# Two steps of VectorE's row exchanged in the opening stretch of an eight-core transformer kernel

## Chip, cores and metric

One Trainium2 chip, all 8 cores, one launch. Each core computes one half of the tokens of one of four sequences, with no traffic between cores. The metric is the device time in microseconds (us) of the slowest core.

## The reference, cut to what matters

```python
x = x + LN(attn(LN(x)))          # the "mlp" half: eigenstate mixer, gate, silu MLP
x = x + LN(ffn(LN(x)))           # the "ffn" half: dequantised silu MLP
# inside attn:
xn   = LN(x) * n1_g + n1_b
beta = xn @ in_proj_w.T                          # 64 complex channels
c[t] = sum over s <= t of decay**(t-s) * exp(1j*frequency*(t-s)) * beta[s]
out  = couple(c) @ out_proj_w.T
x    = x + sigmoid(xn @ gate_w.T + gate_b) * out
x    = x + silu(LN2(x) @ w1.T + b1) @ w2.T + b2
```

x is (4, 2048, 256). The odd cores hold the second 1024 tokens of a sequence and need, as their starting state of the sum over s, what the first 1024 tokens leave behind. They get it by a weighted sum over those earlier tokens ("the past", 1024 x 256 values). The even cores run the same program on a past of zeros.

## The kernel before

A core's 1024 tokens are four groups of 256. The order of work on each engine is written by hand: the rows LOADS, TENSOR, SCALAR, VECTOR and POOL (L302 to L349) list steps as name:number, and each engine's program is its row run from left to right. An engine does nothing out of this order: a step that waits for a semaphore holds up all that stands behind it.

The opening stretch, up to about 30 us, makes the starting state:

- SP issues the loads in the order of LOADS (L302). The past comes in two halves of 512 KB; the second is issued behind the three small copies `gate_three` (L386), which wait for GpSimd's `split_gate_row`. Behind it stand, among others, the MLP's first weights (`wup_raw`), the last group of x, `coup` and `wout`, and the MLP's second weights (`wdown_raw`).
- VectorE makes a table of powers and angles. `spiral` (L1147 to L1152) writes the table of the first 256 positions, `spiral_T`.
- VectorE's `turn_by_chunk` (L1155 to L1165) makes three 128x128 matrices, `turn_map`, which carry that table on to the next three chunks of 256 positions: two tiny products (`turn_c`, `turn_s`, L1157 and L1158), three TENSOR_SCALAR on 128x128 (L1161) and three SCALAR_TENSOR_TENSOR on 128x128 (L1164). It needs the powers, cosines and sines and the load `const`.
- VectorE's `past_stats` (L1167 to L1173) takes the mean and variance of two row tiles of the past's second half; number 0 the first two, number 1 the other two. It waits for that half's load.
- `x_mean:1` (L1219, its instruction at L1095) makes the shift with which ScalarE normalises the second group of x (`norm_x:1`). `past_variance:0` (L1181, L1182) turns the first half's sums of squares, made by ScalarE, into variances; `past_variance:1` does so for the second half's statistics.
- GpSimd's `past_factor` (L443) turns variances into 1/sqrt.
- TensorE's `turn_spiral:0` to `:3` (L697, L699) transposes the table and applies the three `turn_map`; ScalarE's `scale_spiral` (L837) scales each of the four results by the factors; TensorE's `past_sum:0` to `:3` (L711) multiplies them with the past's rows, with `spiral_total` (L720) between the first two; `couple` (L741) follows in TensorE's row and waits for the loads `coup` and `wout`; then `turn_x:1`, `state_of_offset` (L727, L728) and `state` (L733, L734), which waits for VectorE's `past_dots` (L1201).
- With the state, VectorE runs the first scan (L1266), and the gate, MLP and FFN of the four groups follow.

The steps that the change touches, as they are written:

```python
# turn_by_chunk, step 0, then the products of step 0 (k = 0) and step 1 (k = 1, 2)
nc.vector.tensor_tensor(turn_c, chunk_powers, cos_t[:, C:C + NCH - 1], ALU.mult)
link(nc.vector.tensor_tensor(turn_s, chunk_powers, sin_t[:, C:C + NCH - 1], ALU.mult))
dve.wait_ge(const_in, 16)
for k in range(NCH - 1):
    last = nc.vector.tensor_scalar(turn_part[k], swap, turn_s[:, k:k + 1], -1.0, ALU.mult, ALU.mult)
link(last)
for k in ((0,), range(1, NCH - 1))[step]:
    nc.vector.scalar_tensor_tensor(out=turn_map[k], in0=ident, scalar=turn_c[:, k:k + 1],
                                   in1=turn_part[k], op0=ALU.mult, op1=ALU.add).then_inc(turn_made, 1)
# past_stats
dve.wait_ge(past_loaded[1], 16)
for t in (2 * k, 2 * k + 1):
    last = nc.vector.bn_stats(st_p[1].raw[:, t, :], past[:, HALF + t, :])
```

Of the kernel before, what the change touches and what calls it, by code (L numbers as in the profile page):

```python
# [27 lines left out]
def build(nc, D, K2, M, TOKENS):  # L28
# [41 lines left out]
    with ExitStack() as ctx:  # L70
# [50 lines left out]
        spiral = [spiral_tab[:, c * C:(c + 1) * C] for c in range(NCH)]  # L121
# [171 lines left out]
        def in_order(text):  # L293
# [28 lines left out]
            scale_z:0 activate:29 activate:30 activate:31 scale_z:1 scale_z:2""")  # L322
        VECTOR = in_order("""
            split_frequency:0 angles:0 x_variance:0 angles:1 powers:0 norm_first:0 cosine:0 x_variance:1
            spiral:0 past_stats:0 x_mean:1 turn_by_chunk:0 turn_by_chunk:1 past_variance:0 past_stats:1
            past_variance:1 offsets:0 x_variance:2 rotate_in:0 x_mean:2 x_variance:3 x_ratio:0 offset_share:0
            past_dots:0 x_ratio:1 scan:0 turn_back:0 rotate_in:1 x_mean:3 first_tile:0 first_tile:1 scan:1
            first_shift:0 first_shift:1 turn_back:1 join_turned:1 rotate_in:2 low_x1:0 scan:2 turn_back:2
# [1223 lines left out]
```

## Time and profile before

| what | us |
|---|---|
| three timed runs, median | 149.07 |
| lowest and highest of them | 147.95, 152.82 |
| the profiled execution's own time | 149.04 |
| its span (slowest core, number 5) | 147.0 |
| spans of all eight cores | 143.9 to 147.0 |

The span counts from the first to the last instruction of a core; 149.04 - 147.0 = 2.04 us of the time lie around it. In the profile PE is TensorE's matrix products and PEld its weight loads, DVE is VectorE, ACT ScalarE, POOL GpSimd, SP SyncE, which issues the DMAs. Line numbers (L1164) are those of the code above. Tiles have the names of the code, a number at the end left out, and where several names share one allocation the allocation's: `past` for the rows of the past, `scanned` for `turn_map`, `x2n` for the parts that `turn_map` is made of, `tiny` for the small columns, `spiral_tab` for the four scaled tables. A time in brackets, as [4.09 <-DMA past<-x_past], is the idle time of the engine ahead of the row and what ended it.

### The profile page before, as it was taken

The page shows a single profiled execution, that of the slowest core. Times are in us where ns is not written, and L with a number is a line of the kernel's source. Part 1 is how long each engine was busy: PE and PEld are TensorE (multiplying, and loading weights), DVE is VectorE, ACT ScalarE, POOL GpSimd, SP SyncE. Part 2 cuts the span into 40 slices and gives each one's busy share as a digit, 9 for nine tenths or more (in the row PEclk, how much of TensorE's full clock was granted, in tenths as well). Part 3 has the DMA queues.
Part 4 walks back from the last instruction along what each step waited for, and adds up shares of the span by engine and source line. Part 5 has one row for each costly group of instructions (what it writes and reads, how often), then busy time and mean ns, then how long its engine had stood idle before and what let it go on. Part 6 is the DMA issues. An engine that isn't in the chain of part 4 may idle for free.

```text
span 147.0 us, 2815 instructions; the slowest of 8 cores (143.9 to 147.0 us)
## 1 busy us (share of the span) xinstructions
PE 133.8 (91%) x961; PEld 122.3 (83%) x961; DVE 100.5 (68%) x349; ACT 97.1 (66%) x201; POOL 98.8 (67%) x102
## 2 busy tenths in 40 slices
PE   7977379989799999999999999999999999999950
PEld 5765268867579889999999999988989999999950
DVE  2993499699989489999564979600793508965563
ACT  4078249649569773689888777996526484967810
POOL 2455048905216997598899997999966755388071
PEclk9999978999999999999999999999999999999998
DMA  3784998000490000800600000000000000001032
GB/s 40 222 278 128 298 269 321 7 0 2 154 410 11 0 2 0 283 9 9 276 4 0 0 0 4 0 0 2 0 7 0 0 0 4 0 0 71 0 120 94
DMA packets 3855, 11.13 MB, mean 76 GB/s; under 512 B 641, under 2 KB 1410, under 8 KB 3074
## 3 DMA queue, kind: packets, MB, share of 16 engines
q1 hardware_dynamic: 3698, 10.83, 22.3%
q8 instruction: 7, 0.11, 0.3%
q10 hardware_dynamic: 144, 0.13, 0.3%
q14 instruction: 6, 0.05, 0.2%
HBM read 9.91 MB, written 1.05 MB: 75 GB/s over the span
## 4 chain that ended last, share of the span: by engine, by line
PE 76%; DMA 7%; DVE 5%; POOL 4%; ACT 3%; SPq 2%; issue 2%; DVEq 0%; ACTq 0%; POOLq 0%
PE ps_hid L567 9%; PE ps_hid L569 9%; PE ps_hid L568 9%; PE ps_acc L567 7%; PE ps_acc L568 7%; PE ps_acc L569 7%; DMA past<-x_past 4%; PE ps_gate L651 4%; PE ps_hid L711 3%; PE ps_T L601 3%; PE ps_out L670 3%; DMA gate_row_sb<-gate_row 2%; PE ps_gate L569 2%; PE ps_gate L567 2%; PE ps_gate L568 2%
## 5 line engine op out<-in xcount | busy, mean ns | idle before, releaser
L540 POOL TENSOR_TENSOR hid_lo<-past,hid_hi 128x512 fp32r<-128x512 f32 x30 | 40.6, 1358 | 18.6 <-ACT hid_hi L837 18.1
L1023 ACT ACTIVATE past<-ps_hid,cols_sb 128x256 f32<-128x256 f32 x46 | 19.2, 470 | 11.2 <-PE ps_hid L569 8.8
L837 ACT ACTIVATE hid_hi<-past 128x512 fp32r<-128x512 f32 x31 | 19.6, 632 | 1.0
L567 PE MATMUL ps_acc<-wdown_hi,hid_hi 128*128 128x256 f32 x64 | 18.5, 289 | 0.1
L567 PE MATMUL ps_hid<-x1T_hi,wup_hi 128*128 128x256 f32 x64 | 18.5, 290 | 0.0
L568 PE MATMUL ps_hid<-x1T_lo,wup_hi 128*128 128x256 f32 x64 | 18.0, 282 | 0.0
L569 PE MATMUL ps_hid<-x1T_hi,wup_lo 128*128 128x256 f32 x64 | 18.0, 282 | 0.0
L568 PE MATMUL ps_acc<-wdown_lo,hid_hi 128*128 128x256 f32 x64 | 17.9, 280 | 0.0
L569 PE MATMUL ps_acc<-wdown_hi,hid_lo 128*128 128x256 f32 x64 | 17.9, 280 | 0.0
L567 PEld LDWEIGHTS ps_acc<-wdown_hi,hid_hi 128*128 128x128 f32 x64 | 12.1, 188 | 0.3 <-POOL wdown_lo L512 0.3
L567 PEld LDWEIGHTS ps_hid<-x1T_hi,wup_hi 128*128 128x128 f32 x64 | 12.0, 188 | 0.3 <-issue 0.2
L568 PEld LDWEIGHTS ps_hid<-x1T_lo,wup_hi 128*128 128x128 f32 x64 | 12.1, 188 | 0.0
L568 PEld LDWEIGHTS ps_acc<-wdown_lo,hid_hi 128*128 128x128 f32 x64 | 12.1, 188 | 0.0
L569 PEld LDWEIGHTS ps_acc<-wdown_hi,hid_lo 128*128 128x128 f32 x64 | 12.1, 188 | 0.0
L569 PEld LDWEIGHTS ps_hid<-x1T_hi,wup_lo 128*128 128x128 f32 x64 | 12.1, 188 | 0.0
L1382 DVE SCALAR_TENSOR_TENSOR rows_g<-rows_g,sy_ratio,fc_half 128x256 f32<-128x256 f32 x8 | 5.1, 681 | 9.7 <-POOL fc_half L526 9.6
L837 ACT ACTIVATE past<-ps_T,cols_sb 128x256 f32<-128x256 f32 x16 | 8.1, 556 | 4.2 <-PE ps_T L601 3.6
L1016 ACT ACTIVATE past<-ps_hid,cols_sb 128x512 f32<-128x512 f32 x8 | 5.5, 685 | 7.3 <-PE ps_out L569 5.3
L567 PE MATMUL ps_hid<-x1T_hi,fup_hi 128*128 128x256 f32 x30 | 8.5, 285 | 0.0
L568 PE MATMUL ps_hid<-x1T_lo,fup_hi 128*128 128x256 f32 x30 | 8.5, 282 | 0.0
L569 PE MATMUL ps_hid<-x1T_hi,fup_lo 128*128 128x256 f32 x30 | 8.4, 281 | 0.0
L651 PE MATMUL ps_gate<-wgate_raw,xT 128*128 128x256 f32 x32 | 7.6, 381 | 0.8 <-ACT xT L837 0.8
(262 smaller groups left out, 426.8 us busy)
## 6 DMA issues: line engine op xcount, KB each, us to landing
scales<-s SPq DMA_DIRECT2D x2, 1024.0 KB, 6.2
x_in<-x_own SPq DMA_DIRECT2D x4, 256.0 KB, 6.7
past<-x_past SPq DMA_DIRECT2D x2, 512.0 KB, 6.3
wup_raw<-w SPq DMA_DIRECT2D x1, 1024.0 KB, 9.0
wdown_raw<-w SPq DMA_DIRECT2D x1, 1024.0 KB, 12.2
wup_raw<-q SPq DMA_DIRECT2D x1, 1024.0 KB, 6.1
wdown_raw<-q SPq DMA_DIRECT2D x1, 1024.0 KB, 6.0
out<-rows_g SPq DMA_DIRECT2D x3, 256.0 KB, 2.6
```

The source lines that it names most:

```text
L540: nc.gpsimd.tensor_tensor(low, plain, high.bitcast(F32), ALU.subtract).then_inc(low_done, 1)
L567: nc.tensor.matmul(dst, w_hi, a_hi, start=start, stop=False, **kw)
L568: nc.tensor.matmul(dst, w_hi, a_lo, start=False, stop=False, **kw)
L569: return nc.tensor.matmul(dst, w_lo, a_hi, start=False, stop=stop, **kw)
L601: last = nc.tensor.transpose(ps_T[:, k, t * P:(t + 1) * P], src[:, t, k * P:(k + 1) * P], ident)
L651: last = nc.tensor.matmul(ps_gate[:, t, :], xT[:, b, c, t * P:(t + 1) * P], wgate_raw[:, c, :], start=(c == 0 and t == 0), stop=False, ski ...
L670: last = nc.tensor.matmul(ps_out[:, t, :], back[:, b, k, t * P:(t + 1) * P], weight[:, :], start=(t == 0 and k == 0), stop=(k == len(parts ...
L711: last = nc.tensor.matmul(ps_past, spiral[c][:, t * P:(t + 1) * P], past[:, c * CT + t, :], start=(c == 0 and t == 0), stop=(c == NCH - 1 ...
L837: return nc.scalar.activation(dst, src, ACT.Identity, scale=scale, bias=bias)
L1016: last = nc.scalar.activation(plain.rearrange("p m n -> p (m n)"), ps_hid[:, q % 2, :, :].rearrange("p m n -> p (m n)"), ACT.Silu, bias=bi ...
L1023: last = nc.scalar.activation(plain[:, h, :], hidden(q, h), ACT.Silu, bias=bias[:, m:m + 1])
L1382: last = nc.vector.scalar_tensor_tensor(out=rows_g[:, g, t, :], in0=rows_g[:, g, t, :], scalar=st_y[g].ratio[:, t:t + 1], in1=fc2_half[:, ...
```

## The change

In VECTOR, `turn_by_chunk:0` and `turn_by_chunk:1` now stand ahead of `past_stats:0` and `x_mean:1`, right behind `spiral:0`:

```diff
-            spiral:0 past_stats:0 x_mean:1 turn_by_chunk:0 turn_by_chunk:1 past_variance:0 past_stats:1
+            spiral:0 turn_by_chunk:0 turn_by_chunk:1 past_stats:0 x_mean:1 past_variance:0 past_stats:1
```

The change was announced as this and a new order of the first loads (the gate row ahead of x, the past's second half ahead of wgate). The two kernels have one and the same row of loads, so that part is in neither of them as a difference; the line above is the whole of it.

VectorE's instructions at that place, before (-) and now (+); `scales` is the table `spiral_T`, `scanned` the three matrices, `sp_raw` the past's statistics and `sx_shift` the shift of x:

```order
 L1150 SCALAR_TENSOR_TENSOR scales,tiny<-scales,sin_t 64x256
-L1171 BN_STATS sp_raw<-past 128x6 x2
-L1095 TENSOR_SCALAR sx_shift<-sx_mv,sx_factor 128x1 x2
 L1157 TENSOR_TENSOR tiny<-tiny,cos_t 128x3
 L1158 TENSOR_TENSOR tiny<-tiny,sin_t 128x3
 L1161 TENSOR_SCALAR x2n<-const_sb,tiny 128x128 x3
 L1164 SCALAR_TENSOR_TENSOR scanned<-const_sb,tiny,x2n 128x128 x3
+L1171 BN_STATS sp_raw<-past 128x6 x2
+L1095 TENSOR_SCALAR sx_shift<-sx_mv,sx_factor 128x1 x2
 L1181 TENSOR_SCALAR sp_var<-sp_squares 128x4
 L1182 TENSOR_SCALAR sp_var<-sp_squares 128x4
```

Eight instructions of `turn_by_chunk` have passed the two statistics and the two shifts; everything ahead and behind stands as it did.

TensorE's instructions that read those matrices and the loads behind them, the same in both kernels, with the semaphores that each waits for:

```order
L697 MATMUL ps_hid<-const_sb,scales 128x128 [waits spiral_made,const_in]
L699 MATMUL ps_hid<-scanned,scales 128x128 [waits turn_made,spiral_made,const_in]
L699 MATMUL ps_out<-scanned,scales 128x128 [waits turn_made,spiral_made,const_in]
L699 MATMUL ps_acc<-scanned,scales 128x128 [waits turn_made,spiral_made,const_in]
L711 MATMUL ps_hid<-past,spiral_tab 128x256 [waits past_loaded0,spiral_done]
L720 MATMUL ps_hid<-tiny,const_sb 128x1 [waits turn_made,spiral_done]
L741 MATMUL ps_acc<-wout_raw,coup_sb 128x256 [waits spiral_done,coup_in,wout_in]
L601 MATMUL ps_T<-const_sb,rows_g 128x128 [waits xn_done,const_in,T_read]
L727 MATMUL ps_hid<-tiny,const_sb 128x1 [waits offset_made]
L733 MATMUL ps_hid<-tiny,const_sb 128x1 [waits dots_made]
```

Nothing moved here; the rows of ScalarE, GpSimd and SyncE are the same too.

## Rows read from the trace of the kernel before

**Rows 1.** Spans and mean granted clock by core

```profile
core 3: 146.0 us, clock 0.989
...
core 5: 147.0 us, clock 0.986
...
core 7: 146.1 us, clock 0.983
```

**Rows 2.** Busy time by stretch, core 5: us, engines, PEclk, DMA share, GB/s

```profile
20.00:24.00 4.00, 3.62 (x17) 2.95 (x16) 3.80 (x26) 3.31 (x10) 3.33 (x4) 0.58 0.99 287
...
40.00:140.00 100.00, 99.61 (x769) 95.41 (x769) 66.66 (x206) 73.98 (x144) 77.06 (x64) 1.00 0.11 42
```

**Rows 3.** Chain that ended last, core 5: start us, us, what

```profile
10.25 6.29 DMA past<-x_past
...
19.54 1.02 POOL sp_factor L443
```

**Rows 4.** VectorE's timeline, core 5: start us, us, engine, line, operation

```profile
12.40 0.08 DVE L1150 DVE_READ_ACCUMULATOR scales<-scales,sin_t 64x1 f32 x1
16.56 0.75 DVE L1171 BATCH_NORM_STATS2 sp_raw<-past 128x6 f32<-128x256 f32 x2 [4.09 <-DMA past<-x_past]
...
17.47 0.15 DVE L1157 TENSOR_TENSOR tiny<-tiny,cos_t 128x3 f32<-128x3 f32 x1
...
19.23 0.16 DVE L1181 TENSOR_SCALAR sp_var<-sp_squares 128x4 f32<-128x4 f32 x1
```

**Rows 5.** ScalarE's timeline, core 5

```profile
17.59 1.09 ACT L837 ACTIVATE rows_g<-x_in,sx_shift,sx_factor 128x256 f32<-128x256 f32 x2 [3.50 <-DVE sx_shift L1095]
20.65 0.63 ACT L837 ACTIVATE spiral_tab<-ps_hid,sp_factor 128x128 f32<-128x128 f32 x2 [1.97 <-POOL sp_factor L443]
```

**Rows 6.** TensorE's timeline, core 5

```profile
15.46 0.38 PE L697 MATMUL ps_hid<-const_sb,scales 128*128 128x128 f32 x2
18.94 0.68 PE L699 MATMUL ps_hid<-scanned,scales 128*128 128x128 f32 x4 [3.10 <-DVE scanned L1164]
...
21.33 2.07 PE L711 MATMUL ps_hid<-past,spiral_tab 128*128 128x256 f32 x4 [0.38 <-ACT spiral_tab L837]
...
24.07 2.84 PE L711 MATMUL ps_hid<-past,spiral_tab 128*128 128x256 f32 x12
26.74 0.59 PE L741 MATMUL ps_acc<-wout_raw,coup_sb 128*128 128x256 f32 x2
...
28.01 0.38 PE L733 MATMUL ps_hid<-tiny,const_sb 128*128 128x1 f32 x2
```

**Rows 7.** TensorE's timeline, core 3

```profile
20.80 1.13 PE L711 MATMUL ps_hid<-past,spiral_tab 128*128 128x256 f32 x4 [0.82 <-ACT spiral_tab L837]
...
22.72 2.84 PE L711 MATMUL ps_hid<-past,spiral_tab 128*128 128x256 f32 x12
25.39 0.59 PE L741 MATMUL ps_acc<-wout_raw,coup_sb 128*128 128x256 f32 x2
...
26.84 0.38 PE L733 MATMUL ps_hid<-tiny,const_sb 128*128 128x1 f32 x2
```

**Rows 8.** DMA issues of SyncE, core 3: start us, us

```profile
14.65 0.44 SPq L386 DMA_DIRECT2D wout_raw<-wout  x1
```

**Rows 9.** DMA view, core 3: KB each, us from issue to landing

```profile
wout_raw<-wout SPq DMA_DIRECT2D x1, 128.0 KB, 10.6
```

**Rows 10.** DMA issues of SyncE, core 5

```profile
14.15 0.45 SPq L386 DMA_DIRECT2D wout_raw<-wout  x1
```

**Rows 11.** DMA view, core 5

```profile
wout_raw<-wout SPq DMA_DIRECT2D x1, 128.0 KB, 10.3
```

**Rows 12.** TensorE's timeline, core 7

```profile
21.39 4.52 PE L711 MATMUL ps_hid<-past,spiral_tab 128*128 128x256 f32 x12
```

**Rows 13.** GpSimd's timeline, core 5

```profile
12.56 1.36 POOL L473 TENSOR_TENSOR sx_factor<-sx_var,minus_half 128x2 f32<-128x2 f32 x2
```

**Rows 14.** VectorE's timeline, core 0

```profile
14.60 0.75 DVE L1171 BATCH_NORM_STATS2 sp_raw<-past 128x6 f32<-128x256 f32 x2 [2.05 <-DMA past<-x_past]
```

## The prediction

> **What bounds the kernel now.** I read the spans by core first, then the busy time by stretch, then the chain that ended last, and then the timelines of the engines in the stretch that the change touches. The spans [rows 1] show which core the time is taken from: core 5 with 147.0 us, cores 7 and 3 close behind with 146.1 and 146.0. What is worth anything must be worth it on all three. The stretches of core 5 [rows 2] show that from 40 to 140 us TensorE is busy 99.61 of 100 us at a granted clock of 1.00: that part is a fixed amount of TensorE work, and the kernel ends earlier only if the work ahead of it does. The change lies in that opening stretch.
>
> There the chain [rows 3] goes back to one transfer, the past's second half, issued at 10.25 and landed 6.29 us later, at 16.54. VectorE [rows 4] ends the table of the first chunk at 12.48 and stands still for 4.09 us until that landing, because `past_stats:0` waits at the head of its row. Behind that wait stands `turn_by_chunk`, which needs nothing of the past. TensorE [rows 6] has transposed the first table by 15.84 and idles 3.10 us for the three matrices. After the landing VectorE does the statistics, then the matrices, and only then the variances; GpSimd's factor starts at 19.54 [rows 3], ScalarE's scaling at 20.65 [rows 5], the past's sum at 21.33 and the state's product (L733) at 28.01 [rows 6]. All that follows hangs on that state.
>
> **The change, part by part.** It moves eight instructions and nothing else: no DMA, no wait is added or taken away, no queue is passed but VectorE's own.
>
> *The block in its new place.* From the start of its first instruction to the start of the first variance the block takes 19.23 - 17.47 = 1.76 us [rows 4]. It now begins at about 12.5, in the 4.09 us of idle time, and is over by 14.3, some 2.2 us ahead of the landing. On a core with a short gap it still fits: core 0 idles 2.05 us there [rows 14]. Cost in its new place: nothing, hidden by the wait for the transfer; where the cover is shorter than the block, the difference is lost.
>
> *The block gone from its old place.* Statistics and the shift of x stay where they are, right after the landing. The variances come 1.76 us earlier, and with them GpSimd's factor (19.54 to 17.78) and ScalarE's scaling. Is ScalarE free? Its `norm_x:1` is released by the shift, which doesn't move: it runs 17.59 to 18.68, and the scaling would begin at 20.65 - 1.76 = 18.89 [rows 5]. Free, with 0.2 us to spare. Is TensorE free? The products of the three matrices took at most 2.0 us even where the clock was low: they begin at 18.94, and 0.38 us of idle time lie ahead of 21.33, so they end by 20.95 [rows 6]. From 15.84 they are done by 17.84, and the past's sum begins at 21.33 - 1.76 = 19.57. So the past's sum starts 1.76 us earlier on core 5: a gain of 1.76 us so far, and the same on any core whose idle gap holds the block.
>
> *What is late next.* Behind the past's sum TensorE's row holds `couple`, which waits for the loads of `coup` and `wout`, issued one after the other; behind it stand `turn_x:1`, the offset's products and the state, so what holds `couple` up holds up the state. The change doesn't make those loads faster. On core 5 it lands at 14.15 + 10.3 = 24.45 [rows 10, 11]; `couple` began at 26.74 and would begin at 24.98: still behind the load by 0.53. On core 3 the load lands at 14.65 + 10.6 = 25.25 [rows 8, 9], and `couple` begins at 25.39 [rows 7], 0.14 us after it. It can't begin 1.76 us earlier; it can move by 0.14. From `couple` to the state's product lie 26.84 - 25.39 = 1.45 us on core 3 and 28.01 - 26.74 = 1.27 on core 5; the second is TensorE without a pause, so core 3 has 0.18 more if it is TensorE that ends last there. Core 3 gains 0.1 to 0.3 us, and I take 0.14, its slack before the load.
>
> *The clock.* On core 5 the granted clock averages 0.58 from 20 to 24 us [rows 2], so it was mostly on the 1.2 GHz level, after TensorE had idled 3.10 us and then run for a microsecond. From the start of the past's sum to its end core 5 needs 24.07 + 2.84 - 21.33 = 5.58 us, core 3, whose clock stayed up, 22.72 + 2.84 - 20.80 = 4.76 [rows 6, 7]: the low clock cost core 5 0.82 us. With the matrices' products moved forward the idle time is one gap of some 19.57 - 17.84 = 1.7 us where it was 3.10 and 0.38. Core 7 paid more in its sum: 4.52 us for the twelve products that took core 3 2.84 [rows 12, 7], 1.68 us. Since cores 5 and 7 fell and core 3 didn't, I take no gain for the clock in the sum, and keep 0.82 as a bound on the good side and 1.68 on the bad one.
> By the Trainium skill (TensorE: Matmul & The Clock Gate, Part 1) the monitor behind this runs freely, so the same kernel loses a different stretch from run to run. The different fates of cores 3, 5 and 7 agree with it; by that rule core 5's 0.82 would sometimes come back and sometimes not, whatever the change does.
>
> *GpSimd beside the block.* In 12.56 to 13.92 GpSimd does two small powers, 1.36 us in all [rows 13]; nothing shows it slowing VectorE or being slowed at that place, since VectorE idled. I take 0. If one of the two held the block up whole, it would be 0.68 us, hidden in the 4.09 of core 5 and not in the 2.05 of core 0, where 1.76 + 0.68 - 2.05 = 0.39 would be lost of 1.76.
> The Trainium skill (SBUF — State Buffer, Who interferes with whom) has a rule that speaks against the move: VectorE instructions with two SBUF inputs, and single-input ones in a two-port mode, contend with GpSimd instructions that read SBUF, and the loser waits for the whole instruction. No row of before shows this pair. By it core 0 would gain 1.37 and not 1.76, and the sum for the chip would stand, as core 0 isn't last.
>
> *The sum.* Core 5: 147.0 - 1.76 = 145.24. Core 7: 146.1 - 1.76 = 144.3. Core 3: 146.0 - 0.14 = 145.86. The last core is now core 3, and it waits for a load. With the 2.04 us around the span of the profiled execution (149.04) that is 147.9 us, 1.14 us or 0.8% less. The profiled execution stands at the median of the runs shown (149.07). A difference of 2% is about what a measurement of this kernel can tell from no change.
>
> **The rivals.**
> *The loads don't bind.* If in the run the slow cores get `wout` as core 5 did, with slack for the whole shift, the last core is one like core 5: 149.04 - 1.76 = 147.3, and 146.5 where the 0.82 of the clock comes back too. For it: core 5 itself has 0.53 to spare. Against it: core 3's 0.14.
> *The load takes it all.* If `wout` lands on the last core just ahead of today's `couple`, the gain is nil: 149.0 us. On core 5 that needs a landing at some 26.6, 12.4 us after its issue; 10.3 and 10.6 are shown. A landing halfway leaves 148.3.
> *Slower, by the clock.* On a core like 3 TensorE would now idle, between the sum's earlier end (22.72 + 2.84 - 1.76 = 23.8) and the load (25.25), 1.45 us in a place where it had none. If the clock falls after that gap as it fell on cores 5 and 7, the low stretch lies on the products behind it, which the scan waits for. Its price is up to core 7's 1.68 us, against a gain of 1.14: 149.6 us. It decides from a price of 1.14 on. For it: cores 5 and 7 both ran a part of their opening stretch at the low pace [rows 6, 12]. Against it: core 3 idled 0.82 us ahead of its sum and then did it at the full pace [rows 7].
> *The announced second half.* A new order of loads would bring the past sooner, but the rows of SyncE are the same, so I count nothing for it.
>
> **How the numbers follow.** The forecast, limited by the load to 147.3 to 148.3 us, gets 0.52. The loads don't bind, 146.4 to 147.3: 0.25. The load takes it all, 148.3 to 149.1: 0.11. Slower by the clock, 149.1 to 150.7: 0.12. The range of 8 in 10 leaves out a little below the second case and most of the last: 146.5 to 149.2. Faster by over 2% means under 146.1, more than the whole shift and the clock together (146.5): 0.05. Slower by over 2% means above 152.0, more than any price found here: 0.02. Within 2%: 0.93.
>
> **What would show it right or wrong.** In the profile after, VectorE should show the eight instructions between about 12.5 and 14.3 us and the idle time before `past_stats:0` cut by some 1.8 us, still ended by the past's transfer. The factor's start minus the landing of the past's second half should fall from 19.54 - 16.54 = 3.0 us to about 1.2. On at least one core TensorE should wait for `wout` or `coup` ahead of L741, and the slowest core should be one of these. From 40 us on nothing should change. I am wrong if the block lasts much longer than 1.8 us in its new place, if the past's transfer lands later by as much as the block, if L741 starts without a wait on the slowest core (then the first rival), or if a stretch at a clock near 0.5 appears behind L741.

## The result, and the profile after

| | median us | lowest to highest | executions |
|---|---|---|---|
| before | 149.11 | 147.80 to 152.82 | 10 |
| changed | 149.78 | 149.09 to 151.15 | 10 |

The ratio is 1.0102, with a 95% interval of 1.0059 to 1.0144: in this comparison the changed kernel is 1% slower, where 0.8% faster was forecast. Two later comparisons of the same two kernels, told below, gave 0.9981 and 0.9922. The comparisons leave disturbed executions out by a limit drawn from each kernel's own fastest one, so a ratio moves with a single low value: in the third, 6 of the changed kernel's 13 executions count. Over the executions that count in the three, the changed kernel's median is 148.67 us (23 executions); that of the kernel before, over the comparisons of all the experiments below, is 148.57 (87). So 1.14 us of gain were forecast, and none can be seen. The three ratios lie further apart than their intervals allow for, so differences of a per cent between single comparisons of this kernel settle little. The third alone would have met the forecast's 0.992, and that would have been luck.

The profiled execution of the changed kernel took 149.54 us. Its spans by core:

```profile
core 0: 147.0 us, clock 0.977
...
core 3: 145.0 us, clock 0.977
core 4: 142.5 us, clock 0.990
core 5: 147.5 us, clock 0.974
...
core 7: 145.8 us, clock 0.972
```

Beside [rows 1], core 3 gained 1.0 us, but core 5 lost 0.5, and it is still the last. The spread over the eight cores grew from 3.1 to 5.0 us.

The first step did what it should. VectorE's timeline on core 5, as [rows 4]:

```profile
12.50 0.08 DVE L1150 DVE_READ_ACCUMULATOR scales<-scales,sin_t 64x1 f32 x1
12.61 0.16 DVE L1157 TENSOR_TENSOR tiny<-tiny,cos_t 128x3 f32<-128x3 f32 x1
...
13.64 0.88 DVE L1164 SCALAR_TENSOR_TENSOR scanned<-const_sb,tiny,x2n 128x128 f32<-128x128 f32 x3
16.32 0.75 DVE L1171 BATCH_NORM_STATS2 sp_raw<-past 128x6 f32<-128x256 f32 x2 [1.80 <-DMA past<-x_past]
...
17.22 0.16 DVE L1181 TENSOR_SCALAR sp_var<-sp_squares 128x4 f32<-128x4 f32 x1
```

The block lies from 12.61 to 14.52 us, and of the 4.09 us of idle time 1.80 are left. On cores 0, 3, 4 and 7 no wait for the past is left at all: there it had landed when the block ended. The chain of core 5 gives the rest:

```profile
10.74 5.56 DMA past<-x_past
...
17.53 1.02 POOL sp_factor L443
...
22.13 5.28 PE ps_hid L711 x12
```

The past landed at 16.30 and the factor started at 17.53, 1.23 us later, where it was 3.0. Up to here the forecast holds to 0.1 us. The 5.28 us of L711 don't. TensorE's timeline on core 5, as [rows 6]:

```profile
16.57 0.61 PE L699 MATMUL ps_acc<-scanned,scales 128*128 128x128 f32 x4
19.31 1.13 PE L711 MATMUL ps_hid<-past,spiral_tab 128*128 128x256 f32 x4 [2.13 <-ACT spiral_tab L837]
...
21.99 5.42 PE L711 MATMUL ps_hid<-past,spiral_tab 128*128 128x256 f32 x12
27.25 0.60 PE L741 MATMUL ps_acc<-wout_raw,coup_sb 128*128 128x256 f32 x2
...
28.51 0.38 PE L733 MATMUL ps_hid<-tiny,const_sb 128*128 128x1 f32 x2
```

The sum starts 2.02 us earlier than before (19.31 for 21.33), and the state's product 0.50 later (28.51 for 28.01): the span grew by the same 0.5. From its start to its end the sum took 21.99 + 5.42 - 19.31 = 8.10 us, against 4.76 on a core at the full clock [rows 7]. There is no wait ahead of L741 on this core. Behind the state nothing differs: from the state's product to the end of the span it is 118.99 us both times (147.0 - 28.01 and 147.5 - 28.51). The busy time by stretch of core 5 says why (columns as [rows 2], the granted clock third from the end):

```profile
16.00:20.00 4.00, 1.87 (x14) 1.62 (x13) 3.58 (x25) 2.45 (x7) 1.80 (x2) 1.00 0.95 277
20.00:24.00 4.00, 4.00 (x16) 3.37 (x15) 3.41 (x17) 3.16 (x8) 2.74 (x4) 0.55 0.99 341
24.00:28.00 4.00, 4.00 (x14) 3.19 (x13) 1.28 (x9) 1.24 (x4) 4.00 (x5) 0.60 0.36 150
40.00:140.00 100.00, 99.55 (x766) 95.40 (x767) 67.16 (x208) 73.43 (x144) 76.92 (x64) 1.00 0.11 40
```

TensorE idled 2.13 us at the full clock, and then did the whole sum, without a pause, mostly at the low level. From 40 us on nothing changed.

On six of the eight cores TensorE now waits for `wout` ahead of L741: 2.84, 1.43, 1.16, 1.61, 2.45 and 1.07 us on cores 0, 1, 2, 3, 6 and 7. Core 0 has the longest wait. Its timeline of TensorE:

```profile
18.87 2.84 PE L711 MATMUL ps_hid<-past,spiral_tab 128*128 128x256 f32 x12
24.54 1.22 PE L741 MATMUL ps_acc<-wout_raw,coup_sb 128*128 128x256 f32 x2 [2.84 <-DMA wout_raw<-wout]
...
27.12 0.56 PE L733 MATMUL ps_hid<-tiny,const_sb 128*128 128x1 f32 x2
```

its `couple` and state before the change:

```profile
23.96 0.59 PE L741 MATMUL ps_acc<-wout_raw,coup_sb 128*128 128x256 f32 x2
...
25.41 0.38 PE L733 MATMUL ps_hid<-tiny,const_sb 128*128 128x1 f32 x2
```

and its busy time by stretch after it:

```profile
24.00:28.00 4.00, 3.46 (x15) 3.17 (x16) 0.52 (x4) 1.32 (x3) 2.35 (x3) 0.51 0.43 138
28.00:32.00 4.00, 4.00 (x15) 3.23 (x16) 2.91 (x7) 1.81 (x5) 0.00 (x0) 0.63 0.00 0
```

Here the sum is done early at the full clock, the load ends the wait, and the low clock (0.51, then 0.63) lies on all that follows: `couple` takes 1.22 us where core 5's took 0.60. Its state comes 1.71 us later than before the change (27.12 for 25.41): 0.58 because `couple` starts later, at the load's landing, and 1.13 between `couple` and the state, which take 2.58 us where they took 1.45. Of the six cores that wait, four show a low clock from 24 to 28 us (0.51, 0.71, 0.80 and 0.64 on cores 0, 3, 6 and 7); on cores 1 and 2 it stayed at 1.00. So two mechanisms stand side by side: core 5 has the low clock in the sum and no wait, core 0 the wait and the low clock behind it.

### The profile page after: what moved, and what is told of

It reads as the page before. It is cut to its first block, busy times and chain, and to the rows that moved or that the text cites. A ratio compares the mean times of both kernels' runs of the same rounds, so it can differ in the third digit from the quotient of the medians.

```text
span 147.5 us, 2815 instructions; the slowest of 8 cores (142.5 to 147.5 us)
## 1 busy us (share of the span) xinstructions
PE 135.8 (92%) x961; PEld 124.0 (84%) x961; DVE 100.6 (68%) x349; ACT 97.1 (66%) x201; POOL 98.7 (67%) x102
## 4 chain that ended last, share of the span: by engine, by line
PE 77%; DMA 6%; POOL 5%; DVE 4%; ACT 3%; SPq 2%; issue 1%; DVEq 0%; ACTq 0%; POOLq 0%
PE ps_hid L567 9%; PE ps_hid L569 9%; PE ps_hid L568 9%; PE ps_acc L567 7%; PE ps_acc L568 7%; PE ps_acc L569 7%; PE ps_hid L711 4%; DMA past<-x_past 4%; PE ps_gate L651 4%; PE ps_T L601 3%; DMA gate_row_sb<-gate_row 3%; PE ps_out L670 3%; PE ps_gate L569 2%; PE ps_gate L567 2%; PE ps_gate L568 2%; SPq L386 1%
## 5 line engine op out<-in xcount | busy, mean ns | idle before, releaser
L711 PE MATMUL ps_hid<-past,spiral_tab 128*128 128x256 f32 x16 | 6.5, 582 | 2.1 <-ACT spiral_tab L837 2.1
```

Of the source, the lines that this page charges most:

```text
L711: last = nc.tensor.matmul(ps_past, spiral[c][:, t * P:(t + 1) * P], past[:, c * CT + t, :], start=(c == 0 and t == 0), stop=(c == NCH - 1 ...
```

## The experiments

Theory A: the clock. The time that the shift frees on TensorE becomes idle time, the clock falls behind it, and the low stretch lies on products that the state waits for. Theory B: the load. The wait for `wout` ahead of `couple` takes the gain. From e14 on, a rival D stands beside them: the first comparison was chance, and the change is a plain small gain that the load limits. The table has every run. Under "full" stands the median span of the cores whose granted clock, averaged over the span, is above 0.99, under "low" the share of cores where it is below 0.982 (two limits chosen here), over the executions that count. The runs were done on five chips: e1 to e5 on one, e6 to e9, e10 to e13, e14 to e17, and e18 with e19 on one each.

| run | what | ratio to before (95%) | full, us | low |
|---|---|---|---|---|
| kernel before, pooled | | 1 | 145.0 | 0.21 |
| the result above | the change | 1.0102 (1.0059 to 1.0144) | 143.9 | 0.42 |
| e1_couple_late | + `couple` behind the state | 0.9922 (0.9874 to 0.9971) | 143.4 | 0.19 |
| e2_products_held | + the matrices' products held | 0.9912 (0.9868 to 0.9955) | 144.2 | 0.12 |
| e3_fill_both | + idle products in both gaps | 0.9994 (0.9957 to 1.0031) | 145.2 | 0.02 |
| e5_wout_early | + `coup`, `wout` loaded earlier | 0.9970 (0.9923 to 1.0016) | 144.3 | 0.25 |
| e6_late_and_held | e1 and e2 together | 0.9954 (0.9914 to 0.9994) | 143.6 | 0.25 |
| e7_before_couple_late | before + `couple` late | 0.9974 (0.9937 to 1.0010) | 144.9 | 0.22 |
| e8_fill_couple_only | the second gap filled | 1.0002 (0.9965 to 1.0039) | 144.2 | 0.36 |
| e9_fill_sum_only | the first gap filled | 0.9955 (0.9915 to 0.9995) | 144.5 | 0.21 |
| e10_changed_again | the change, again | 0.9981 (0.9937 to 1.0025) | 143.8 | 0.33 |
| e14_square_changed | the change, a third time | 0.9922 (0.9874 to 0.9969) | 143.9 | 0.21 |
| e15_square_held | as e2 | 0.9938 (0.9864 to 1.0011) | 144.2 | 0.29 |
| e16_square_late | as e1 | 0.9970 (0.9923 to 1.0016) | 143.3 | 0.34 |
| e17_square_both | as e6 | 0.9952 (0.9912 to 0.9993) | 143.6 | 0.22 |
| e11_announced_loads | + the announced loads | 0.9883 (0.9840 to 0.9927) | 142.9 | 0.23 |
| e13_loads_held | + loads, held | 0.9830 (0.9769 to 0.9890) | 142.8 | 0.12 |
| e12_loads_late_held | + loads, late, held | 0.9817 (0.9766 to 0.9869) | 142.4 | 0.12 |
| e19_loads_late | + loads, late | 0.9826 (0.9769 to 0.9883) | 142.6 | 0.12 |
| e18_loads_alone | before + loads | 0.9825 (0.9776 to 0.9874) | 142.5 | 0.12 |

**e1_couple_late.** `couple` goes behind the state, so that the load can't hold the state up. In TENSOR (a / stands for the end of a line, and the lines are cut):

```diff
-past_sum:3 couple:0 turn_x:1 / state_of_offset:0 state:0 beta:1
+past_sum:3 turn_x:1 / state_of_offset:0 state:0 couple:0 beta:1
```

> The changed kernel with couple put behind the state in TensorE's row, so that the state no longer waits for the loads coup and wout. Theory A (what costs is TensorE's clock: the products with the three matrices left the gap before the past's sum, TensorE idles in longer pieces there and ahead of couple, and the clock falls to its low level on the way to the state): the wait ahead of couple is gone from the path, the idle time ahead of the past's sum stays; about 148.0 to 149.0 us, ratio 0.995 to 1.000 to the kernel before; low-clock stretches only behind the past's sum. Theory B (only the wait for the load costs, the low clock is incidental): the whole shift comes through, about 147.2 us, ratio 0.987. Theory C (neither, the past's transfer itself lands later): unchanged, ratio about 1.01.

TensorE's timeline on core 3 of this run:

```profile
20.67 2.84 PE L711 MATMUL ps_hid<-past,spiral_tab 128*128 128x256 f32 x12
...
25.14 0.38 PE L733 MATMUL ps_hid<-tiny,const_sb 128*128 128x1 f32 x2 [0.74 <-DVE tiny L1201]
25.61 0.68 PE L741 MATMUL ps_acc<-wout_raw,coup_sb 128*128 128x256 f32 x2
```

The load is off the path, and the state now waits for VectorE's dots. The ratio is 0.9922, between what theory A (0.995 to 1.000) and theory B (0.987) expected. A core at the full clock ends at 143.4 us, 0.5 below the changed kernel: that much of the wait for `wout` such a core gets back. Together with the 1.1 us of the change itself (145.0 to 143.9) it makes 1.6, near the 1.76 of the shift.

**e2_products_held.** The three matrices' products are held until the past's first variances are made, so that TensorE idles ahead of them and not ahead of the sum. In `turn_spiral`:

```diff
                 if c:
+                    if c == 1:
+                        pe.wait_ge(var_made, VARIANCE["past_variance", 0])
                     pe.wait_ge(turn_made, c)
```

> The changed kernel, but TensorE holds the products with the three matrices back until the variances of the past's first half are made, so that they stand just ahead of the past's sum again, as before the change. VectorE's order stays as changed. Theory A: the idle piece right ahead of the past's sum goes, the clock falls there less often, the wait for wout stays: ratio 1.000 to 1.005. Theory B: no difference to the changed kernel, ratio about 1.01. Theory C: about 1.01.

TensorE's timeline on core 0 (lines of this kernel stand two further down: L713 is L711, L743 is L741):

```profile
17.14 1.13 PE L713 MATMUL ps_hid<-past,spiral_tab 128*128 128x256 f32 x4
...
19.06 2.84 PE L713 MATMUL ps_hid<-past,spiral_tab 128*128 128x256 f32 x12
23.46 0.70 PE L743 MATMUL ps_acc<-wout_raw,coup_sb 128*128 128x256 f32 x2 [1.56 <-DMA wout_raw<-wout]
```

The wait for `wout` is all there, 1.56 us on this core, and yet the ratio is 0.9912 and not 1.01. That speaks against theory B as the whole account, and so do the changed kernel's own cores at the full clock, which end 1.1 us sooner with the wait in place. It is below what theory A expected too (1.000 to 1.005). All eight cores of this profile did the twelve products in 2.84 us.

**e3_fill_both.** Idle products (into a spare tile, no part of the result) fill both gaps: 16 ahead of the past's sum, 12 ahead of `couple`.

```diff
+        IDLE = {("couple", 0): 12, ("past_sum", 0): 16, ...
             def past_sum(c):
+                if c == 0:
+                    keep_busy("past_sum", c, ps_T[:, 0, :])
             def couple(_):
+                keep_busy("couple", 0, ps_T[:, 0, :])
```

> The changed kernel with idle products on TensorE: 16 ahead of the past's sum and 12 ahead of couple, to keep it busy over the two gaps; no wait is taken away. Theory A: the low-clock stretches between 17 and 31 us go or become rare, the wait for the load stays: 147.3 to 148.2 us, ratio 0.985 to 0.995. Theory B: the wait for the load stays and idle products delay the sum: ratio 1.01 or more. Theory C: about 1.01.

TensorE's timeline on core 3 (L713 is L711, L744 is L741):

```profile
16.89 1.91 PE L580 MATMUL ps_T<-idle_rows 128*128 128x256 bf16 x16
18.64 1.03 PE L713 MATMUL ps_hid<-past,spiral_tab 128*128 128x256 f32 x4
...
22.98 1.47 PE L580 MATMUL ps_T<-idle_rows 128*128 128x256 bf16 x12
25.17 0.70 PE L744 MATMUL ps_acc<-wout_raw,coup_sb 128*128 128x256 f32 x2 [0.72 <-DMA wout_raw<-wout]
```

Only 2 cores of 96 are low, the fewest of all kernels here. But the sum starts right behind the idle products, so they lie on the path: a core at the full clock ends at 145.2 us, no sooner than before the change, and the ratio is 0.9994, where theory A expected 0.985 to 0.995. The clock was bought with the shift. Nor is all spread the clock's: with hardly a low core left, the slowest core still ends at 146.9 us (median), 1.7 behind a core at the full clock.

**e5_wout_early.** `coup` and `wout` are issued right behind the past's second half.

```diff
-past:1 gain_rows:0 win_rows:0 / w1:0 x:3 later_rows:0 coup:0 wout:0 w2:0
+past:1 coup:0 wout:0 gain_rows:0 win_rows:0 / w1:0 x:3 later_rows:0 w2:0
```

> The changed kernel with the loads coup and wout issued right behind the past's second half, ahead of the gains, the input rows and the MLP's first weights. Theory A: TensorE no longer waits ahead of couple, the idle time ahead of the past's sum stays: ratio 0.995 to 1.000, low clock only behind the past's sum. Theory B: ratio 0.987. Theory C: about 1.01. In both A and B the first weights land some 0.6 us later, which may hold ScalarE up by as much.

0.9970, with 1 inside the interval. To free the load by issuing it sooner gave no gain that can be told from none. The trace of core 1 shows where the freed time went: ScalarE's line, then VectorE's, then TensorE's.

```profile
21.87 2.00 ACT L837 ACTIVATE wup_hi<-wup_raw 128x1024 fp32r<-128x1024 f32 x2 [1.67 <-DMA wup_raw<-w]
```

```profile
24.94 0.42 DVE L1201 CUSTOM_DVE_ANT_0 x2n<-win_rows_sb,ps_hid 128x256 f32<-128x256 f32 x1 [0.42 <-ACT win_rows_sb L837]
```

```profile
22.65 0.59 PE L741 MATMUL ps_acc<-wout_raw,coup_sb 128*128 128x256 f32 x2
...
25.88 0.38 PE L733 MATMUL ps_hid<-tiny,const_sb 128*128 128x1 f32 x2 [0.71 <-DVE tiny L1201]
```

`couple` no longer waits, on any core, but on all eight the state now waits for VectorE's dots (`past_dots`). On this core the MLP's first weights (`wup_raw`), which stand behind the two loads now, come late: ScalarE waits 1.67 us for them before it gets to `win_rows`, and the dots wait for `win_rows`. The state comes 3.23 us behind the start of `couple` (25.88 - 22.65), where it was 1.34 on this core in the changed kernel's first profile (26.51 - 25.17).

**e6 to e9.** e1 and e2 together; `couple` late in the kernel before, as a control; each fill alone.

> Both edits on the changed kernel: couple behind the state, and the matrices' products held until the variances of the past's first half. Theory A (idle pieces of TensorE, then a low clock, cost more than the shift brings): neither gap is left whole, so the shift of 1.76 us comes through on nearly all cores and the clock rarely falls: 146.3 to 147.3 us, ratio 0.980 to 0.990, below each edit alone. If the two edits cure the same thing: ratio 0.991, as either alone. If holding the products itself costs time: above 0.992.

> The kernel before with couple behind the state, as a control. Theory A: before the change TensorE does not wait for wout and its idle time is elsewhere, so nothing to gain but a few tenths from the shorter row: ratio 0.995 to 1.003. If couple's place is worth something by itself, whatever VectorE does: ratio 0.992 or less, and the gain of the same edit on the changed kernel says nothing about the change.

> The changed kernel with 12 idle products ahead of couple alone, none ahead of the past's sum. Theory A with the gap ahead of couple as the main culprit: low clock behind L741 gone, ratio 0.993 to 1.000. Theory A with the gap ahead of the past's sum as the main culprit: ratio 1.005 to 1.01. Theory B (the load's wait itself): about 1.01.

> The changed kernel with 16 idle products ahead of the past's sum alone, none ahead of couple. Theory A with the gap ahead of the sum as the main culprit: ratio 0.993 to 1.000. With the gap ahead of couple as the main culprit: ratio 1.005 to 1.01, low clock behind L741. The idle products themselves may delay the sum by up to 1.5 us on cores whose gap is short.

e7 says that the place of `couple` is worth nothing that can be told without the change (full-clock cores 144.9, before 145.0): e1's half microsecond is the change's own wait. e6 doesn't add up its two parts: 0.9954, on another chip, is above either alone. The two fills differ little, and neither settles in which gap the clock is lost.

**e10_changed_again.** The changed kernel, unaltered, once more.

> The changed kernel itself, unaltered, on one chip with the three runs beside it, as their control. If its loss belongs to the kernel: ratio 1.005 to 1.014 again, with a low clock for part of the stretch to the state on a third or more of the cores. If it belonged to the chip or the hour of the first comparison: ratio 0.99 to 1.00, and the theory of the clock loses its main witness.

The 1.0102 is not repeated: 0.9981, in the range that was expected if the loss belonged to the first comparison and not to the kernel. But the low sum is there again, on the same core, and that core is again the slowest. TensorE's timeline, the stretch from 20 to 24 us, and the span of core 5:

```profile
18.60 1.13 PE L711 MATMUL ps_hid<-past,spiral_tab 128*128 128x256 f32 x4 [1.43 <-ACT spiral_tab L837]
...
20.95 5.47 PE L711 MATMUL ps_hid<-past,spiral_tab 128*128 128x256 f32 x12
```

```profile
20.00:24.00 4.00, 4.00 (x13) 3.44 (x14) 3.03 (x15) 2.84 (x6) 2.39 (x3) 0.51 1.02 370
```

```profile
core 5: 146.8 us, clock 0.975
```

**The square, e14 to e17.** The changed kernel, and it with `couple` late, with the products held, and with both, all four beside each other. Theory A wants the two held kernels clearly below the changed one.

> The changed kernel, a corner of a square of four on one chip. Theory A (the shift is there on undisturbed cores, about 1 us, and is taken back by the wait for wout and a clock that falls more often): ratio 0.998 to 1.008; mean low-clock time of a core above that of the kernel before. Rival D (nothing but chance in the first comparison, the change is a plain small gain limited by the load): ratio 0.988 to 0.995.

> The changed kernel with the matrices' products held until the variances of the past's first half. Theory A: 0.7% or more below the changed kernel beside it, ratio 0.988 to 0.994, mean low-clock time of a core under that of the changed kernel by a microsecond or more. Rival D: the same as the changed kernel beside it, within 0.3%.

> The changed kernel with couple behind the state. Theory A: the undisturbed cores end 0.5 us sooner than the changed kernel's, the clock falls as before in the gap ahead of the sum: 0.3 to 0.7% below the changed kernel beside it. Rival D: the load's wait is all there is, so this edit gives the whole rest of the shift, ratio 0.986 to 0.990.

> Both edits. Theory A: undisturbed cores as with couple behind the state, low-clock time as with held products: ratio 0.985 to 0.993, the lowest corner of the square. Rival D: as with couple behind the state alone.

It fails: 0.9922, 0.9938, 0.9970 and 0.9952, with intervals that overlap, and the held kernels are not lower, nor have they a smaller share of low cores throughout (0.29 and 0.22 beside 0.21). What e2 seemed to show of a mend does not repeat (e15's ratio rests on three executions). Rival D fits the changed kernel (0.988 to 0.995 was expected) and the held one beside it, but not e16, which it put at 0.986 to 0.990, and not the first two comparisons of the changed kernel. In the profile of e14 the slowest core is once more the one with a slow sum, core 4:

```profile
core 4: 144.9 us, clock 0.984
```

```profile
20.20 4.52 PE L711 MATMUL ps_hid<-past,spiral_tab 128*128 128x256 f32 x12
```

**The announced loads, e11 to e13, e18 and e19.** The order of loads that the change was announced with and that is in neither kernel, put on the changed kernel (e11), with the mends (e12, e13, e19), and on the kernel before with VectorE's row left as it was (e18). In LOADS (what follows in the row is the same, and cut):

```diff
-cols:0 x:0 gate_row:0 win:0 const:0 past:0 x:1 wgate:0 x:2 gate_rows:0 past:1 gain_rows:0 ...
+cols:0 gate_row:0 x:0 win:0 const:0 past:0 x:1 past:1 wgate:0 x:2 gate_rows:0 gain_rows:0 ...
```

> The changed kernel with the announced second part added: the gate row's load ahead of x, the past's second half ahead of wgate. Theory A: the past lands some 5 us sooner, TensorE ends its sum sooner and then waits the longer for wout, whose landing moves little: the longer gap ahead of couple is followed by a low clock on most cores; ratio 1.000 to 1.015. If the past's transfer is what matters for the time: 2 to 3 us less, ratio 0.980 to 0.985.

> The announced loads with couple behind the state and the matrices' products held until the variances of the past's first half. Theory A: no wait for wout on the way, short gaps; what ends last is the landing of the MLP's first weights, which ScalarE rounds ahead of the row shift that the state needs: 145.5 to 147.0 us, ratio 0.975 to 0.988. If the gain of the edits doesn't add to an earlier past: 0.990 to 0.996.

> The announced loads with the matrices' products held, couple where it was. Theory A: the gap ahead of couple is there in full, several us, and so is the low clock behind it: ratio 0.998 to 1.012, clearly above the run beside it that has couple behind the state. If the held products alone cure the clock: 0.990 or less.

> The kernel before with the announced order of loads alone (gate row ahead of x, the past's second half ahead of wgate), VectorE's row unchanged. If the past lands before VectorE has ended the first table, there is no idle time for the matrices to fill and the order of VectorE's steps matters little: undisturbed cores as with both parts (142.9 us), ratio 0.984 to 0.992. If the VectorE part still carries its shift: 144.0 us and more, ratio 0.993 to 1.000.

> The changed kernel with the announced loads and couple behind the state, the products not held. If the load's wait is what is left: undisturbed cores under 142.9 us, near 142.5 as with all three edits, ratio 0.978 to 0.986. If the held products are what brought the last half per cent: 0.988, as with the loads alone on the changed kernel.

All five are faster, by 1.2 to 1.8%, with medians from 146.17 to 146.99 us. And e18, with VectorE's row as before, is as fast as the rest: 0.9825, beside 0.9826 for e19 on the same chip, which has the change and the late `couple` besides. So the loads carry the gain by themselves, and with them the change adds nothing that can be told. Theory A expected no gain from e11 (1.000 to 1.015) and e13 (0.998 to 1.012) because of a longer wait ahead of `couple`; both came faster, at 0.9883 and 0.9830, and in the profile of e11 only core 5 waits there, 0.60 us. Core 5 of e18 shows what the loads do, in SyncE's issues, then VectorE's timeline, then TensorE's:

```profile
3.90 0.43 SPq L382 DMA_DIRECT2D past<-x_past  x1
```

```profile
12.33 0.08 DVE L1150 DVE_READ_ACCUMULATOR scales<-scales,sin_t 64x1 f32 x1
12.44 0.75 DVE L1171 BATCH_NORM_STATS2 sp_raw<-past 128x6 f32<-128x256 f32 x2
```

```profile
16.74 0.61 PE L699 MATMUL ps_acc<-scanned,scales 128*128 128x128 f32 x4
17.21 1.13 PE L711 MATMUL ps_hid<-past,spiral_tab 128*128 128x256 f32 x4
...
19.13 2.84 PE L711 MATMUL ps_hid<-past,spiral_tab 128*128 128x256 f32 x12
...
23.26 0.38 PE L733 MATMUL ps_hid<-tiny,const_sb 128*128 128x1 f32 x2
```

The second half is issued at 3.90 us and not at 10.25 [rows 3], since it no longer stands behind the copies that wait for GpSimd. It is there when VectorE has ended its table, and the 4.09 us gap that the change wanted to use is gone. TensorE goes from the matrices into the sum without a wait and does it at the full clock, as on all eight cores in the profiles of e11 and e18. The state comes at 23.26 us where it was 28.01, 4.75 earlier, and core 5's span is 142.4 us where it was 147.0, 4.6 less.

## Why the prediction was wrong

**The block in its new place, and the block gone from the old one: right.** The forecast was a factor 1.2 us behind the landing; it came 1.23 behind it. That GpSimd's powers beside it wouldn't hold it up was right to within 0.1 us. From its first start to its last end the block took 1.91 us (12.61 to 14.52); before, with GpSimd idle, it took 1.85 by the same measure (17.47 to 19.32), of which the working's 1.76 leaves out the overlap with the next instruction. Its last row before, on core 5:

```profile
18.44 0.88 DVE L1164 SCALAR_TENSOR_TENSOR scanned<-const_sb,tiny,x2n 128x128 f32<-128x128 f32 x3
```

**The load ahead of `couple`: right in kind, too small a term.** The wait came on six cores of eight. To take it away gives a core at the full clock some 0.5 us (143.9 with it, 143.4 and 143.3 without, in e1 and e16), where the state then waits for VectorE's dots; with the wait such a core keeps 1.1 us of the shift. Core 3, which was to move by 0.14 us, starts L741 at 23.75 where it was 25.39 [rows 7], and still waits 1.61 for the load: SyncE issued `wout` at 12.91 in this execution and not at 14.65 [rows 8], so it landed 1.5 us sooner (12.91 + 10.8 = 23.7 for 25.25). Core 3 after the change:

```profile
23.75 0.70 PE L741 MATMUL ps_acc<-wout_raw,coup_sb 128*128 128x256 f32 x2 [1.61 <-DMA wout_raw<-wout]
```

The load's own place moves by more from one execution to the next than the slack that I read from one.

**"The last core is now core 3, and it waits for a load": wrong. This is the step that failed, and what failed it is the clock.** The working priced each core at the clock that it had shown in one execution, took "no gain for the clock in the sum", kept 1.68 us as the bound on the bad side and gave a loss by it 0.12. The slowest core was core 5, without a wait for a load, and its low clock cost 8.10 - 4.76 = 3.34 us, twice the bound and nearly twice the shift; before the change it had cost this core 0.82. The idle time ahead of its sum came out longer than the working's 1.7 us, 2.13, since the matrices' products ran at the full clock and took 1.50 us (15.68 to 17.18) and not 2.0. The rival "slower, by the clock" has the mechanism of the second slowest core, core 0: a wait ahead of L741 and a stretch near 0.5 behind it. That its 149.6 us is what the profiled execution took (149.54) is luck: core 5 set that time, by the clock in its sum and without the wait.

**Where the gain went, over many executions.** In all three comparisons the changed kernel's cores at the full clock ended 1.1 to 1.2 us sooner (145.0 to 143.9, 143.8 and 143.9). The low ones didn't: 145.4 us before, 145.5 changed, each pooled. Before, a low core stood only 0.4 us behind a core at the full clock; after, 1.7. The time is that of the slowest of eight. In 19 of the 23 executions of the changed kernel that was a low core, before in 27 of 87, and in each of its three profiles it was a core whose sum ran at the low clock (core 5, core 5, core 4). So the gain of the others isn't seen, which fits no change (148.67 for 148.57). What made the slowest core before, where it was mostly not one of the low ones, wasn't taken apart. That a low stretch was cheap before because part of it lay on time in which TensorE waited anyway is my reading of [rows 6] and of core 5 above; no run took it apart.

**What stays open.** Whether the change makes the low clock more frequent: 0.42, 0.33 and 0.21 of the changed kernel's cores were low, and 0.15 and 0.17 of the cores of the kernel before beside the second and third of these, but the square found no order in it. The three ratios fall with these shares (1.0102, 0.9981, 0.9922), yet executions count by their time, which lowers both together, so that is no independent witness. Theory A is therefore shown as the mechanism of the slowest core in the three profiles, not as a cause that the mends remove. And the sign of the change: 1.0102, 0.9981 and 0.9922 can't be told from no change together, nor from the 0.992 that was forecast, and why the first lay above the others wasn't found.

## What to carry to other kernels

Where one core of several sets the time, a gain must be asked of the core that will be last, at the clock that it may have, and not of each core as one profile showed it: a shift of 1.8 us on one engine is not seen in the time of the slowest core, where stretches at the low clock cost up to 3.3. Work moved into an idle gap frees that time further down, where it can turn into new waits of the next engine, as it did here. Before filling a gap, ask what makes it: here the load behind it stood in a queue behind something it didn't need, and moving that load took the gap away and gave some 1.8%.

## What the runs showed of the hardware

The low level stayed to the end of a past's sum with TensorE busy 4.00 of 4.00 us in two stretches on end, at 0.55 and 0.60 (core 5: 5.42 us for twelve products that take 2.84 at the full clock; again 5.47 in e10), although the stretch ahead was granted 1.00. The length of the wait ahead of the sum doesn't decide it by itself. In e14 core 2 waited 1.41 us and core 4 waited 1.03; core 2 then took 2.84 us for its twelve products and core 4 took 4.52. In the first profile core 6 waited 0.85 us and took 2.84; in e10 core 4 waited 0.90 and took 4.52.

By the Trainium skill (TensorE: Matmul & The Clock Gate, Part 1) the monitor runs freely, and where a kernel meets it differs from run to run. The traces agree: in three profiles of one and the same kernel the twelve products were slow on core 5 alone, then on cores 0, 4, 5 and 7, then on core 4 alone.
